# The last layer of a small language-model tower on tiles of eight time steps, beside the recurrence

### What is the reference?

```
projected = (x + conv(x)) @ in_w.T + in_b            # 64 states
delta     = tanh(x @ dt_w.T + dt_b) @ tr_w.T
state     = silu(delta[t] + state) + projected[t]    # one step after the other, t = 0..127
h         = h + states @ out_w.T + out_b
```

```
gate, y = fp4(xn) @ fp4(w_gate).T, fp4(xn) @ fp4(w_up).T     # xn = layernorm(h)
h       = h + fp4(silu(gate) * y) @ fp4(w_down).T
```

### Which lines change?

1. The last layer works on tiles of **eight time steps of all 16 sequences** (128 rows) instead of one sequence each. Tile j needs only the steps up to 8j+7, and its work is placed between the steps of the recurrence in all engines' orders: tiles 0 to 2 on the x side during the first 40 steps, then each tile of the main loop carries eight steps of the recurrence (tiles 0 to 10).
2. `hidden` is turned from [time, sequence] tiles to [time-and-sequence, tile] by 16 SBUF-to-SBUF copies of 128 KB on SP (`by_time`, in the space of the expert weights), issued when the front stage has finished. The result is stored with the matching arrangement.
3. `drive` (projected + delta of the next step) is computed directly in the front stage's `deltas`; `delta_all`, the drive pieces and the copy of u_0 are gone.
4. The x side runs a tile further ahead: x of tile j+3, outputs of tile j+4, `states` of tile j+5 beside h of tile j.
5. Rounding: the scales are kept negative, ACT computes the rounding size as Abs(value times 2^22) in bfloat16 (`x_sizes`, `h_sizes`), and DVE does two scalar_tensor_tensor instructions (max with the least size, then add; max, then subtract) where it did four. ACT's order has the sizes ahead of the gate Silu. The weights' rounding in the front stage keeps its ten steps.
6. The loops of the last layer are written out instead of rolled.

```diff
-            def over_steps(eng, step): ...
+        AHEAD = 40
+        def steps_beside(j):
+            return range(min(T, AHEAD + STEPS * j), min(T, AHEAD + STEPS * (j + 1)))
...
 @block.sync
+            sp.wait_ge(h3_done, SEQS)
+            for j in range(TILES):
+                sp.dma_start(by_time[:, j, :], hidden[STEPS*j:STEPS*(j+1), :, :]).then_inc(turned[min(j, 2)], 16)
...
 @block.gpsimd
+            def states(j):
+                pool.wait_ge(silu_done, STEPS * (j + 1))
+                wait(pool, outp_done, j - 1)
...
-            pool.wait_ge(silu_done, T)
+            states(0); rstd_of(3, 0, 1); states(1); rstd_of(3, 1, 2); x_rescaled(0); states(2)
+            x_rescaled(1); rstd_of(3, 0, 3); states(3); x_rescaled(2); rstd_of(3, 1, 4); states(4)
+            for j in range(TILES):
+                h_rescaled(j)
+                if j + 4 < TILES: rstd_of(3, j % 2, j + 5)
+                if j + 3 < TILES: x_rescaled(j + 3)
+                if j + 5 < TILES: states(j + 5)
...
 @block.tensor
+            outp(0); outp(1); x_transposed(0); outp(2); gate_up(0); x_transposed(1); outp(3)
+            for j in range(TILES):
+                if j + 4 < TILES: outp(j + 4)
+                if j + 1 < TILES: gate_up(j + 1)
+                if j + 2 < TILES: x_transposed(j + 2)
+                h_transposed(j)
+                down(j)
...
 @block.scalar
+            def sizes(values, dst, steps, n):
+                act.wait_ge(steps[4], n)
+                nc.scalar.activation(dst, values, ACT.Abs, scale=MAGIC).then_inc(steps[5], 1)
...
+            (40 gated steps, with x_sizes(0) after 20, x_transposed(0) after 25, x_sizes(1) after 29,
+             x_sizes(2), silu(0), x_transposed(1) after 37)
+            for j in range(TILES):
+                beside = steps_beside(j)
+                gated_beside(beside[0:3])
+                h_sizes(j)
+                gated_beside(beside[3:4])
+                if j + 3 < TILES: x_sizes(j + 3)
+                gated_beside(beside[4:8])
+                if j + 1 < TILES: silu(j + 1)
+                if j + 2 < TILES: x_transposed(j + 2)
+                h_transposed(j)
...
 @block.vector, fp4(k, ...)
-                elif k == 5: V.tensor_scalar(mag.bitcast(I32), tmp.bitcast(I32), EXPONENT_BITS, HALF_BIT, and, or)
-                elif k == 6: V.tensor_scalar(mag, mag, 1.5, MAGIC, ALU.max, ALU.mult)
-                elif k == 7: V.tensor_tensor(tmp, tmp, mag, ALU.add)
-                elif k == 8: V.tensor_tensor(tmp, tmp, mag, ALU.subtract)
+                elif k == 6: V.scalar_tensor_tensor(out=tmp, in0=size, scalar=LEAST_SIZE, in1=tmp, max, add)
+                elif k == 7: V.scalar_tensor_tensor(out=tmp, in0=size, scalar=LEAST_SIZE, in1=tmp, max, subtract)
...
 @block.vector, deltas(u)
-                    V.tensor_scalar(step_major(delta_all, u), pback[u][0:STATE, 0:T], 1.0, None, ALU.mult)
+                    V.tensor_scalar(u_now[:, one column], pback[u][0:STATE, 0:1], 1.0, None, ALU.mult)
+                    V.tensor_tensor(step_major(drive, u, T - 1), pback[u][0:STATE, 1:T],
+                                    step_major(proj_all, u, T - 1), ALU.add)
...
 @block.vector, the main loop's order for tile j (advance = one step of the recurrence, 8 for j < 11):
+  h0 x0(j+3) h1 advance h2 x1 h3 advance x2 h4 advance x3 x4 add_outp(j+4) advance h6 x_stats(j+4)
+  advance h7 x_aggregate(j+4) result(j-1) advance x6(j+3) advance x7(j+3) advance x_norm(j+4) h_product(j+1)
```

More of the change, by code:

```diff
@@ L1108, in _, with fp4 @@
             V = nc.vector
-            def fp4(k, src, tmp, mag, sc, steps, n):
+            def fp4(k, src, tmp, size, sc, steps, n):
                 s3, t3 = (x.rearrange("p (b e) -> p b e", e=BLOCK) for x in (src, tmp))
@@ L1506, in _, with result @@
-            over_steps(dve, step)
-            result(PAIRS - 1, 1, SEQS, 16 * (PAIRS - 1))
+                    dve.wait_ge(hm_ready, j + 1)
+                fp4(k, hm[:, u, :], hm[:, u, :], hsize[:, u, :], hsc[:, u], qh, j + 1)
+            def result(j):
+                dve.wait_ge(down_done, j + 1)
+                wait(dve, stored[j % 2], 16 * (j // 2))
+                V.tensor_tensor(res[:, j % 2, :], pdown, by_time[:, j, :], ALU.add).then_inc(res_ready, 1)
+            for t in range(11):
+                advance(t)
@@ new lines, in _ @@
+            add_outp(0)
+            advance(11)
+            x_stats(0)
+            advance(12)
+            x_aggregate(0)
+            advance(13)
+            advance(14)
+            x_norm(0)
+            for k in range(5):
+                x_fp4(k, 0)
+                advance(15 + k)
+            add_outp(1)
+            advance(20)
+            x_fp4(6, 0)
+            x_stats(1)
+            advance(21)
+            x_fp4(7, 0)
+            x_aggregate(1)
+            advance(22)
+            advance(23)
@@ new lines, in _ @@
+            x_norm(1)
+            for k in range(5):
+                x_fp4(k, 1)
+                advance(24 + k)
+            add_outp(2)
+            advance(29)
+            x_fp4(6, 1)
+            x_stats(2)
+            advance(30)
+            x_fp4(7, 1)
+            x_aggregate(2)
+            advance(31)
+            advance(32)
+            x_norm(2)
+            for k in range(5):
+                x_fp4(k, 2)
+                if k < 4:
+                    advance(33 + k)
+            h_product(0)
@@ new lines, in _, with advance_beside @@
+            add_outp(3)
+            advance(37)
+            x_fp4(6, 2)
+            x_stats(3)
+            advance(38)
+            x_fp4(7, 2)
+            x_aggregate(3)
+            advance(39)
+            x_norm(3)
+            for j in range(TILES):
+                third, fourth = j + 3 < TILES, j + 4 < TILES
+                beside = steps_beside(j)
+                def advance_beside(x):
+                    for t in beside[x:x + 1]:
+                        advance(t)
+                h_fp4(0, j)
+                if third:
+                    x_fp4(0, j + 3)
+                h_fp4(1, j)
+                advance_beside(0)
+                h_fp4(2, j)
+                if third:
+                    x_fp4(1, j + 3)
+                h_fp4(3, j)
+                advance_beside(1)
+                if third:
+                    x_fp4(2, j + 3)
+                h_fp4(4, j)
+                advance_beside(2)
+                if third:
+                    x_fp4(3, j + 3)
+                    x_fp4(4, j + 3)
+                if fourth:
+                    add_outp(j + 4)
+                advance_beside(3)
+                h_fp4(6, j)
+                if fourth:
+                    x_stats(j + 4)
+                advance_beside(4)
+                h_fp4(7, j)
+                if fourth:
+                    x_aggregate(j + 4)
+                if j > 0:
+                    result(j - 1)
+                advance_beside(5)
+                if third:
+                    x_fp4(6, j + 3)
+                advance_beside(6)
+                if third:
+                    x_fp4(7, j + 3)
+                advance_beside(7)
+                if fourth:
+                    x_norm(j + 4)
+                if j + 1 < TILES:
+                    h_product(j + 1)
@@ L1511 @@
+            result(TILES - 1)
 def kernel(**inputs):
```

387 lines of the change are left out of this document (174 added, 213 removed).

### What did one profiled run look like?

One profiled execution on the slowest core, in us unless ns is written; L12 is line 12 of the kernel. 1 busy time (PEld: TensorE's weight loads), 2 busy tenths in 40 slices (PEclk: granted clock), 3 DMA queues, 4 the chain that ended last, 5 costly groups with the idle time before them and its releaser, 6 DMA issues.

```text
span 707.0 us, 9883 instructions
## 1 busy us (share of the span) xinstructions
PE 559.4 (79%) x3252; PEld 353.1 (50%) x3260; DVE 484.6 (69%) x1266; ACT 234.0 (33%) x744; POOL 142.6 (20%) x244
## 2 busy tenths in 40 slices
PE   3798989989989989899899898100278889888995
PEld 2574656655665665564665674100035444545553
DVE  1454556876866876867758647444559999999983
ACT  1361253253362371361451551444211121221210
POOL 6316501101101001010010001000214334243310
PEclk9988999999999999999999899655588999999997
DMA  7501100000000000000000000000000000000000
GB/s 204 190 9 38 31 1 1 1 0 0 0 0 0 0 0 0 0 0 0 0 0 0 0 2 0 0 0 0 0 1 8 7 15 7 16 10 12 15 15 15
DMA packets 11464, 10.60 MB, mean 15 GB/s; under 512 B 2795, under 2 KB 10676, under 8 KB 11444
## 3 DMA queue, kind: packets, MB, share of 16 engines
q1 hardware_dynamic: 10164, 8.25, 3.7%
q0 software_dynamic: 1280, 2.11, 1.0%
HBM read 8.25 MB, written 2.10 MB: 15 GB/s over the span
## 4 chain that ended last, share of the span: by engine, by line
PE 48%; DVE 25%; ACT 10%; issue 9%; POOL 4%; another core or an unknown queue 1%; DMA 1%; SPq 1%; DVEq 1%; POOLq 0%; ACTq 0%
PE psum L598 16%; PE psum L629 5%; ACT probs L930 4%; ACT probs L1071 4%; DVE u_now L1421 3%; PE psum L538 3%; DVE y_tok L1134 3%; PE psum L847 2%; PE psum L674 2%; PE psum L869 2%; PE psum L643 2%; DVE stats L1186 2%; PE psum L517 2%; PE psum L552 2%
## 5 line engine op out<-in xcount | busy, mean ns | idle before, releaser
L598 PE MATMUL psum<-expw_sb,n2T 128*128 128x512 f32 x256 | 119.1, 609 | 0.0
L403 POOL TENSOR_TENSOR rstd<-meanvar,ln_eps_col 128x1 f32<-128x1 f32 x64 | 21.2, 332 | 421.1 <-DVE meanvar L1190 420.9
L847 PE MATMUL psum<-wguT,n2T 128*128 128x512 f32 (+1 forms) x192 | 81.4, 574 | 0.5 <-ACT n2T L899 0.5
L930 ACT ACTIVATE probs<-psum,neg_max 128x128 f32<-128x128 f32 x256 | 68.7, 402 | 27.4 <-DVE neg_max L1208 27.4
L598 PEld LDWEIGHTS psum<-expw_sb,n2T 128*128 128x128 f32 x256 | 47.2, 195 | 47.6 <-issue 47.6
L832 PE MATMUL psum<-outw_sb,stT 65*128 65x256 f32 x32 | 12.3, 473 | 61.2 <-POOL stT L454 59.0
L1208 DVE TENSOR_REDUCE neg_max<-psum 128x4 f32<-128x512 f32 x64 | 40.5, 684 | 29.2 <-PE psum L542 20.9
L847 PEld LDWEIGHTS psum<-wguT,n2T 128*128 128x128 f32 x192 | 35.9, 193 | 41.5 <-issue 36.3
L869 PE MATMUL psum<-wdT,probsT 128*128 128x256 f32 x192 | 54.5, 420 | 1.3 <-ACT probsT L899 1.3
L1082 ACT ACTIVATE wgu_tmp<-psum 128x704 f32<-128x704 f32 x16 | 12.1, 758 | 124.2 <-PE psum L847 124.2
L517 PE MATMUL psum<-ident,n_tok 128*128 128x128 f32 x128 | 26.0, 294 | 32.8 <-POOL n_tok L459 24.4
(11 more groups left out here) (159 smaller groups left out, 1046.0 us busy)
## 6 DMA issues: line engine op xcount, KB each, us to landing
expw_sb<-in_expert_w SPq DMA_DIRECT2D x8, 256.0 KB
result<-res SPq DMA_DIRECT2D x16, 128.0 KB, 1.7
w_raw<-in_w_down SPq DMA_DIRECT2D x1, 704.0 KB, 9.3
w_raw<-in_w_gate SPq DMA_DIRECT2D x1, 640.0 KB, 7.1
w_raw<-in_w_up SPq DMA_DIRECT2D x1, 640.0 KB, 8.1
wexp_sb<-in_w_expand SPq DMA_DIRECT2D x1, 256.0 KB, 3.1
wproj_sb<-in_w_project SPq DMA_DIRECT2D x1, 256.0 KB, 3.1
hidden<-in_emb_table,ids_sb POOLq DMA_INDIRECT x16, 4.8
```

Of the source, the lines that this page charges most:

```text
L598: last = mm(pq[:, g, :], n2T[:, u, k, :], expw_sb[:, k, EPQ * g:EPQ * (g + 1), :].rearrange("p e n -> p (e n)"), start=(k == 0), stop=(k = ...
L847: last = mm(pgu[u][:, c0:c1], xqT[:, u, k, :], wguT[:, k, c0:c1], start=(k == 0), stop=(k == KD - 1))
L930: last = nc.scalar.activation(probs[:, u, h, :], pq[:, g, j * T:(j + 1) * T], ACT.Exp, bias=neg_max[:, u, h:h + 1])
```

### How fast was the old version?

| | |
|---|---|
| median of 3 runs | 709.83 us (705.86 to 711.46) |
| the profiled execution's own time | 708.69 us |
| its span | 707.0 us |
| mean granted PE clock | 0.918 of full |
| PE busy | 559.4 us (79%) |
| DVE busy | 484.6 us (69%) |
| ACT busy | 234.0 us (33%) |
| POOL busy | 142.6 us (20%) |
| front stage, to the first Silu of the recurrence | 0 to 445.5 us |
| recurrence | 445.5 to 503.1 us |
| last layer | 503 to 707.0 us |

### What was predicted before the run?

VectorE was taken to bound the last layer's tile, after a recurrence handed between VectorE and ScalarE. First rescale at 481.7, ten tiles 111.0, then 49.2 and 11.2: span 653.1, plus 1.7 outside, 655 us; range 638 to 678.

### Faster or slower?

Faster: a run takes 8.7% less time than it did.

The changed kernel took 646.36 us (median of 4 runs, 644.06 to 647.84), the kernel before 708.65 on the same chip (705.86 to 711.46): ratio 0.9131, 95% interval 0.9106 to 0.9156. Forecast were 655 us, range 638 to 678. The profiled execution, the shortest of the four, took 644.06 us with a span of 642.0, against a forecast span of 653.1.

What follows compares the result with a forecast made beforehand.

Steps and rivals of the forecast that it cites:

- rival B: Tiles beside the recurrence: small adds slip between GpSimd's instructions, TensorE bounds at 10.3 us; 646 or 641 in all; chance 0.20.
- The front stage: Before the recurrence: delta's move becomes move plus add, taken as 0 (bounds -0.5, +3.2 us); recurrence from 445.5 in both.
- Turning hidden: Sixteen SP copies after the last h3: 0.47 us per issue, landed by about 460, so 0; up to +10 if exposed.
- the whole prologue: First 37 recurrence steps: 16.7 us bare plus 8.2 of in-line work, so product 0 starts at 470.4.
- Rounding in two steps: VectorE's tile: saves 0.7 us on 704 columns and 2.4 on x; 0.15 of ScalarE's sizes shows.
- What comes after h7: Tile's end: advance waits for GpSimd's rescale, gate Silu queues on ScalarE; product 3.9 us after h7, +2.1, tile 11.1.
- C: Tiles: TensorE idles 1.6 to 2.3 us, its clock drops, 12.6 us a tile, 671 us; chance 0.18 with other slips.
- D: ScalarE's sizes: Abs outside Silu's table set, two 1.283 us loads around each of 32 steps, 737 us; chance 0.03.
- E: Last layer still starts after the recurrence's last step, only the rounding is saved, 694 us; chance 0.02.

Runs made afterwards that it cites:

- own semaphores: Changed kernel with a separate semaphore for each of the first four turned tiles; 648.04 us, then 644.97 us beside the changed kernel's 648.72.
- the run with the idle products: 14 unread TensorE products added in the prologue to the kernel with separate semaphores, h transposes first and x_norm behind the gate product; 641.34 us, ratio 0.9017.

### Why the forecast held, and where it missed

The time lies in the stated range, and the overlap and the two-step rounding worked as described; but it is 8.6 us under the 655, outside the narrower 650 to 663, and on rival B's number. The prediction's sum, term by term against the span:

| stretch | predicted | measured |
|---|---|---|
| start to first Silu | 445.5 | 441.3 |
| first Silu to product 0 | 24.9 | 26.6 |
| product 0 to rescale 0 | 11.3 | 10.75 |
| rescale 0 to 10 | 111.0 | 103.76 |
| rescale 10 to 15 | 49.2 | 48.34 |
| rescale 15 to the end | 11.2 | 11.27 |
| span | 653.1 | 642.0 |

The rows behind the last three:

```profile
478.63 1.66 POOL L462 TENSOR_TENSOR hq<-wgu_tmp,hsc 128x704 f32<-128x704 f32 x1 [6.20 <-DVE wgu_tmp L1169]
...
582.39 1.39 POOL L462 TENSOR_TENSOR hq<-wgu_tmp,hsc 128x704 f32<-128x704 f32 x1 [6.72 <-DVE wgu_tmp L1169]
...
630.73 1.38 POOL L462 TENSOR_TENSOR hq<-wgu_tmp,hsc 128x704 f32<-128x704 f32 x1 [8.27 <-DVE wgu_tmp L1169]
```

**The front stage** gave 4.2 us by scatter: kernels with the same front had their first Silu between 441.3 and 448.5, the same kernel at 441.3 and 445.1. No term of the change is in it; that part of the distance is chance, and in this profile it made the span shorter. Most of it arises early: the first add of the experts' sum to hidden starts at 67.0 to 67.4 us in the three profiles with a granted clock of 0.94 from 50 to 80 us (the changed kernel's is one), and at 69.0 to 71.7 in the other nine, at 0.89. Why the clock differs between executions stays open.

**Turning hidden** was costed at nothing, and this step was wrong: a DMA issue of 0.47 us, read from a load from memory, was carried over to copies that turn a layout inside SBUF. They took 1.42 us each, and VectorE waited 3.38 us. That the whole prologue missed by only 1.7 is luck: with own semaphores it takes 23.3 us, 1.6 under my 24.9, so other terms were too long by half of what the wait added; without the wait the whole time was 3.75 us shorter.

**Rounding in two steps** held: 877 ns on 704 columns, at my lower bound, so two tensors and a scalar cost no more than the plain subtract did (0.88). Alone it gave 15.9 us, 691.3 us where 692 to 697 were expected. ScalarE's sizes showed no wait in the tiles beside the recurrence, where 0.15 was charged; in the last four tiles VectorE waited 2.8 us for them in all.

**What comes after h7** is the term that was mis-sized: 3.9 predicted, 3.35 measured. The wait itself came as predicted, one advance per tile held until the rescale ended, 1.17 us. But I let the hold end 1.65 us after h7, and it ended at 1.49; and I charged ScalarE 0.26 for the last Silu and 0.80 for the gate in sequence, where the gate Silu started 0.12 us after the start of the small one (543.24, 543.36) and ended 0.88 after the advance. And I named one last link where there were two: the product came level with the gate Silu and also stood in VectorE's queue behind x_norm, which waited for GpSimd's rstd. Taking the Silu away alone gave 0.06 us a tile, x_norm after it 0.27. With the rest of the loop 0.2 shorter, 0.55 + 0.2 a tile makes the 7.2 us of ten tiles.

**The rivals.** B's time came (646 with TensorE at 10.3 us a tile) but not its mechanism: the advances do wait, TensorE is 9.25 of 10.37 busy, and reordering TensorE and ScalarE gave 0.06. The tile has two limits within some 0.3 us, GpSimd's queue and TensorE with ScalarE behind it. C did not come: the clock is 1.00 in the steady tile, where TensorE idles 1.1 us and not 1.6 to 2.3. Its mechanism exists all the same: with 2.4 us of idle time, in the run with the idle products, the clock fell and cost as much as had been gained. In the changed kernel it is low in the prologue, worth some 0.7 us by that run, and in the last 12 us (0.64, after 4.2 us of idle time). D fell with the one table load, E with the first gate product at 467.88, while the recurrence's last Silu starts at 584.3.

### What carries over to other kernels?

Serial small steps can ride in the gaps of a busy engine almost free (0.3 us for eight that take 3.6 alone), if the queues of all engines are written out so that no small step is the last link; look for what waits next on each engine, for here two limits stood 0.3 us apart and each undone alone showed little. An issue time holds for the kind of transfer it was read from. Where one stage scatters by 4 us, measure from an anchor behind it, as the first Silu here. And filling an engine's idle time in one place can leave a longer gap in the next: look at the stretch behind as well.

### What did the hardware show that I had not expected?

- GpSimd's instructions back to back kept a waiting VectorE instruction out for both: 2.11 us before, 2.25 with the new rounding. The Trainium skill, page "SBUF — State Buffer", section "Who interferes with whom", says that whoever issues first gets the shared ports for the whole instruction. The single hold of 1.17 agrees with that; the step of 2.25 does not, since it was ready at 604.20 and GpSimd's rescale, issued at 604.78, still went first.
- x_norm, one tensor input from SBUF with two per-partition scalars, took 0.63 us beside GpSimd's rescale and 0.41 away from it.
- DMA copies inside SBUF took 1.42 us of SP's queue each, three times a load's issue.
- Two activations in a row overlapped: 0.12 us from start to start, behind one that lasts 0.22.
